# A language-model tower's scan phase: decays of two steps moved from SBUF to PSUM, a state sum moved ahead of other matmuls, and the phase's start and end reordered

## The chip, the cores and the metric

The kernel runs on 1 core of one Trainium2 chip. The metric is the device time of one execution in microseconds (us). Before the change it is 3369.89 us, the median of 3 runs (3367.42 to 3370.56).

## The reference, cut to what matters

A tower of two layers over 32 sequences of 256 tokens, model width 192. Layer 0: token embedding with a linear trace memory, an attention with fixed rotary scores, a mixed-width MLP. Layer 1: the block that this change touches, and a mixture of experts. The block, with K_SP = 7, D_INNER = 384, D_STATE = 16 and D_CONV = 4:

```python
xn = layernorm(x); x_gcn = xn @ gcn_w + gcn_b + conv7(xn)
xm, z = split(xn @ m_in_w); xm = silu(causal_conv4(xm))
dt, Bm, Cm = split(xm @ m_xproj_w); dt = softplus(dt @ m_dt_w + m_dt_b)
# for each channel d and state n:  h[t] = exp(dt[t]*A[d,n]) * h[t-1] + dt[t]*Bm[t,n]*xm[t,d]
y = einsum('lbdn,bln->bld', hs, Cm) + m_D * xm; y = y * silu(z); x_mamba = y @ m_out_w
gate = sigmoid(x_gcn @ gate_gcn_w + x_mamba @ gate_mamba_w + biases)
out = layernorm((gate * x_gcn + (1 - gate) * x_mamba) @ out_w + out_b + x)
```

## The kernel before, in words

The work goes through four phases, each over 16 blocks of 512 tokens (2 sequences). The scan phase is the third. Its functions run in parallel on the engines, one instruction queue each, and meet only in semaphores (an `Event` counts the completions of one kind of step; `at(i, n)` is its n-th of block i). The order on each queue is written out by hand in `body_pe`, `body_act`, `body_dve`, `body_gp` and `body_sp`, each called once per block. Blocks 1 to 14 come in loops or straight code with the same order; block 0 has no block behind it to finish (`back=False`), block 15 none ahead (`front=False`).

A block has 24 steps k. Three channel tiles of 128 channels, two sequences, and four groups of four states give them: one step scans 4 states x 32 channels on the partitions and 4 x 256 times along the free axis. Per step:

- `decay` (L1513, ACT): four exponentials of 128x255 (L1532) write the decay factors, and where the buffer's first column has been overwritten a `reset` (L1508) sets it to zero. `decay_buf` (L1503) gives the place: PSUM banks 0 and 1 or 2 and 3 in turn, or for the steps in `SPARE` a buffer in SBUF. `decay` waits until the last user of that place (`decay_before`, L91) is done: the product of that step on DVE or, for a step in `ON_POOL`, its scan. ACT issues it two steps ahead, a spare one three ahead.
- `dbx_step` (L808, POOL): dt*x times B (L819) into one of 6 buffers `hb` in SBUF, three steps ahead of the scan.
- `scan_dve` (L1965, DVE): the scan (L1970) of decay and dbx. It writes back over the decay, but for the steps in `ON_POOL` (5, 8, 13, 16) into `hb`.
- The product with C: `product_dve` (L1973, L1978) right after the scan, or for the steps in `ON_POOL` `hc_gp_step` on POOL (L822, L824).
- `state_sum` (L1309, PE): eight matmul records with a 0/1 matrix (L1319) add the states up in PSUM bank 4. After steps 7, 15 and 23 a channel tile is whole, and `y_dve` (L1959, L1962, the skip-add) on DVE takes it: the first after scan 8, the second after scan 16, the third after scan 0 of the next block.

Beside the steps a block i also does the front of block i+1 (transposes L1202, convolution in `conv_in` L1215, x and dt projections L1238 and L1245, softplus L1615 to L1625, dt L1927, u in `u_gp` L849, stores and spreads through DRAM by SP, L551 to L606) and the back of block i-1 (gcn L1261, mamba output L1282, gate L1295, fuse L835 to L847, output product L1305 and its copy `out_dve` L1942, layernorm, tail). The pieces that the change and the prediction name:

- The second gating product `yz_gp(.., 1)` (L833, POOL, k = 0, behind dbx 3) is awaited by `z_act(.., 2)` (L1596), behind which ACT does the eight normalisations `xn_act` (L1579) of block i+1, for PE's `transposes_c` at k = 2.
- Gate: `gate_pe` at k = 7 and 9 on PE, `gate_act` (L1646) at the same steps on ACT, behind the decay issued there.
- At k = 11 ACT does silu of the convolution, silu of z, tanh of the gate, and loads its function table twice; at k = 12 decay 14.
- Output: `out_pe` (L1299) at k = 17 ahead of state sum 17, but behind state sum 16, which waits for POOL's product 16. `out_dve` (L1935) after product 17 adds the residual and takes statistics; `var_o_dve` at k = 18. Then variance plus epsilon on ACT (`var_o_act`, k = 18), the power on POOL (`root_o` L790, k = 19), minus the root and the mean times it on ACT (`nb_o_act`, L1564 and L1567, k = 20), the normalisation on ACT (`onorm_act`, L1666, k = 21), and `tail_gp` (L796: times weight, plus bias at L802, plus residual at L806) on POOL at k = 22 and 23.
- PE's gcn matmuls of block i stand at k = 16 to 19 and 21 to 23 (`GCN_AT`), ahead of the state sum of the same step, the rest at k = 0 and 1 of the next block.
- Start: `front_dve`, `front_act`, `front_pe` of block 0; `norm_c(dve, 1)` (variance of block 1's rows) after dt, and `var_c_act`, `nb_c_act` of block 1 after the whole front; POOL's queue holds `rs_c_step` (L787) of blocks 0 and 1, then u of block 0, then dbx. SP stores tiles 0 and 1 of dt and u, then spreads part 0, stores tile 2, spreads part 1.
- End: after block 15 POOL does `diff_gp`, `fuse_gp`, `root_o` and three `tail_gp` steps.

## Time and profile before

| what | value |
|---|---|
| median of 3 runs | 3369.89 us (3367.42 to 3370.56) |
| profiled execution, its own time | 3367.34 us |
| its span, first to last instruction | 3365.4 us |
| mean granted TensorE clock | 0.889 |
| PE busy | 2788.3 us (83%) |
| POOL busy | 1984.5 us (59%) |
| DVE busy | 1857.8 us (55%) |
| ACT busy | 1560.0 us (46%) |

The engines are PE (TensorE matmuls), DVE (VectorE), ACT (ScalarE), POOL (GpSimd) and SP (which issues the DMAs). The busy shares are of the whole span; the scan phase is its middle half, and the last phase, the experts, is full of matmuls. In a timeline row stand the start in us from the span's start, the duration (of a run of like instructions together), the engine, the line, the operation, what it writes and reads, how many instructions, and in brackets how long the engine was idle before it and whose completion ended that. A granted clock of 1.00 is 2.4 GHz, 0.50 is 1.2 GHz. L12 is line 12 of the kernel. Matmuls are pipelined and their ends modelled.

### The profile page before, as it was taken

How to read it: one execution, taken by the hardware profiler on the slowest of the kernel's cores; microseconds unless marked ns; L12 is line 12 of the kernel's file. 1: busy time of each engine (PE TensorE's matmuls, PEld its weight loads, DVE VectorE, ACT ScalarE, POOL GpSimd, SP SyncE). 2: the span in 40 equal slices, each digit the busy share in tenths (PEclk: the TensorE clock that was granted, in tenths of full speed). 3: DMA queues.
4: the chain of work that ended last, by engine and by line, in shares of the span. 5: the costliest groups of instructions: out<-in, count | busy, mean ns of one | idle time of the engine just before them, and what ended most of it. 6: DMA issues, size and time to landing. Idle time of an engine off the chain costs nothing. (4 is left out here: it accounts for less than half of the span.)

```text
span 3365.4 us, 48904 instructions
## 1 busy us (share of the span) xinstructions
PE 2788.3 (83%) x13980; PEld 1708.6 (51%) x13981; DVE 1857.8 (55%) x2953; ACT 1560.0 (46%) x3453; POOL 1984.5 (59%) x1101
## 2 busy tenths in 40 slices
PE   3579999965988888888888888887646499999998
PEld 3457777631232332223322223232235499999998
DVE  2323332216988878888888888888647611111111
ACT  1212222225766666666676766766423233333332
POOL 5401111107889888888989889898648723323333
PEclk9859999976989989889899898998855599999999
DMA  4400000012333322333223332233023377777775
GB/s 118 111 16 15 14 14 14 5 43 93 105 108 102 101 93 77 107 105 107 86 75 105 107 107 95 76 106 108 25 99 101 109 172 163 163 160 164 163 160 118
DMA packets 169122, 320.32 MB, mean 95 GB/s; under 512 B 27716, under 2 KB 108189, under 8 KB 168774
## 3 DMA queue, kind: packets, MB, share of 16 engines
q1 hardware_dynamic: 140230, 286.95, 28.5%
q0 software_dynamic: 28800, 32.40, 5.3%
q8 instruction: 27, 0.44, 0.1%
q14 instruction: 65, 0.53, 0.0%
HBM read 247.28 MB, written 59.49 MB: 91 GB/s over the span
## 5 line engine op out<-in xcount | busy, mean ns | idle before, releaser
L819 POOL TENSOR_TENSOR arena<-arena 128x1024 f32<-128x1024 f32 x336 | 844.1, 2530 | 21.2 <-DMA arena<-u_scratch 18.8
L1970 DVE TENSOR_TENSOR_SCAN ps<-ps,arena 128x1024 f32<-128x1024 f32 x320 | 731.4, 2286 | 105.4 <-ACT ps L1532 78.0
L1532 ACT ACTIVATE ps<-arena,nega 128x255 f32<-128x255 f32 x1280 | 528.7, 458 | 13.1 <-DMA arena<-dt_scratch 13.1
L749 POOL DMA_INDIRECT out_dram<-arena x136 | 212.0, 1559 | 466.2 <-DMA out_dram<-arena 235.1
L1319 PE MATMUL ps<-arena,fold 128*32 128x256 f32 x3072 | 269.7, 429 | 218.8 <-DVE arena L1978 109.4
L1978 DVE TENSOR_TENSOR arena<-ps,arena 128x1024 f32<-128x1024 f32 x320 | 391.7, 1224 | 10.6
L1005 PE MATMUL ps<-arena 96*128 96x128 f32 x3264 | 388.9, 276 | 0.0
L1005 PEld LDWEIGHTS ps<-arena 96*128 96x128 f32 x3264 | 384.7, 193 | 0.0
L1261 PE MATMUL ps<-arena,wconv 128*96 128x512 f32 (+1 forms) x704 | 367.7, 651 | 2.0 <-ACT arena L1621 2.0
L1319 PEld LDWEIGHTS ps<-arena,fold 128*32 128x32 f32 x3072 | 64.4, 113 | 523.7 <-DVE arena L1978 238.9
L1467 ACT ACTIVATE arena<-ps 128x768 f32<-128x768 f32 x136 | 110.3, 811 | 454.2 <-PE ps L1005 454.2
L1021 PE MATMUL ps<-arena 128*128 x1632 | 287.4, 326 | 0.0
L1215 PE MATMUL ps<-arena,wcx 128*128 128x512 f32 x576 | 274.4, 613 | 11.6 <-ACT arena L1588 8.6
L1021 PEld LDWEIGHTS ps<-arena 128*128 128x128 f32 x1632 | 261.8, 190 | 0.0
L770 POOL TENSOR_TENSOR arena<-arena,exps_half 128x4 f32<-128x4 f32 x32 | 32.4, 1011 | 384.1 <-DVE arena L1875 384.1
L2016 DVE TENSOR_SCALAR arena<-ps,arena 128x192 f32<-128x192 f32 x136 | 56.8, 417 | 328.0 <-PE ps L1021 328.0
L1261 PEld LDWEIGHTS ps<-arena,wconv 128*96 128x96 f32 (+1 forms) x704 | 111.0, 176 | 209.7 <-issue 209.5
L1510 ACT ACTIVATE ps<-arena 128x4 f32<-128x4 f32 x320 | 53.9, 169 | 343.8 <-DVE arena L1978 341.5
L1970 DVE TENSOR_TENSOR_SCAN arena<-arena 128x1024 f32<-128x1024 f32 x64 | 207.0, 3235 | 0.0
L824 POOL TENSOR_TENSOR arena<-arena 128x1024 f32<-128x1024 f32 x64 | 150.3, 2348 | 75.8 <-DVE arena L1970 75.8
L1215 PEld LDWEIGHTS ps<-arena,wcx 128*128 128x128 f32 x576 | 104.1, 191 | 150.1 <-issue 124.0
L1157 PE MATMUL ps<-arena 96*128 96x512 f32 x384 | 170.0, 592 | 1.1 <-ACT arena L1485 1.1
(260 smaller groups left out, 4252.8 us busy)
## 6 DMA issues: line engine op xcount, KB each, us to landing
arena<-w_dram SPq DMA_DIRECT2D x136, 576.0 KB, 4.7
arena<-dt_scratch SPq DMA_DIRECT2D x96, 512.0 KB, 3.8
arena<-u_scratch SPq DMA_DIRECT2D x96, 512.0 KB, 5.1
arena<-bc_scratch SPq DMA_DIRECT2D x120, 256.0 KB, 3.7
arena<-slots_scratch SPq DMA_DIRECT2D x136, 97.0 KB, 3.4
dt_scratch<-arena SPq DMA_DIRECT2D x96, 128.0 KB
u_scratch<-arena SPq DMA_DIRECT2D x96, 128.0 KB
out_dram<-H SPq DMA_DIRECT2D x16, 384.0 KB, 2.6
```

The costliest lines, as they stand in the source:

```text
L749: gp.indirect_dma_start(out=out, out_offset=bass.IndirectOffsetOnAxis(ap=tok_s[j], axis=0), in_=ys[j], in_offset=None, compute_op=ALU.add) ...
L819: nc.gpsimd.tensor_tensor(quarters(hb[k % HRING]), quarters(ub[q % 2]), state_row(Bb[j][m], k), ALU.mult)\
L824: nc.gpsimd.tensor_tensor(quarters(hb[k % HRING]), quarters(hb[k % HRING]), state_row(Cb[j][k % GROUPS], k), ALU.mult)\
L1005: last = nc.tensor.matmul(ps[:, 2 * j + f // 3, (f % 3) * P:(f % 3 + 1) * P], w, xT[j][:, k, :], start=(k == 0), stop=(k == KT - 1))
L1021: ins = nc.tensor.matmul(ps[:, 5 + h, 0:D], hTs[h][:, f, :], w, start=(f == 0), stop=(f == FT - 1))
L1157: last = nc.tensor.matmul(ps[:, 6 + f % 2, :], w0[:, k, f * P:(f + 1) * P], x2T[:, k, :], start=(k == 0), stop=(k == KT - 1))
L1215: last = nc.tensor.matmul(ps[:, 5 + f, :], wcx[:, r, f * P:(f + 1) * P], xnT[j][0:P, k, :, tap:tap + SEQ], start=(r == 0), stop=(r == CTAP ...
L1261: last = nc.tensor.matmul(ps[0:KP, 7, :], wconv[0:rows, r, m * KP:(m + 1) * KP], xnT[j][0:rows, k, :, tap:tap + SEQ], start=(r == 0), stop ...
L1319: last = nc.tensor.matmul(ps[32 * s:32 * s + 32, 4, t0:t0 + SEQ], fold[:, :], quarter(hb[k % HRING], s), start=(m == 0), stop=(m == GROUPS ...
L1532: last = nc.scalar.activation(quarter(buf, s)[:, 1:SEQ], quarter(dtb[q % 2], s)[:, 1:SEQ], ACT.Exp, scale=nega[:, c:c + 1])
L1970: V.tensor_tensor_scan(out=buf if k in ON_POOL else da, data0=da, data1=buf, initial=0.0, op0=ALU.mult, op1=ALU.add).then_inc(scan.sem, 1)
L1978: V.tensor_tensor(quarters(hb[k % HRING]), quarters(decay_buf(k)), state_row(Cb[j][k % GROUPS], k), ALU.mult).then_inc(hc.sem, 1)
```

## The change

`SPARE` loses steps 5 and 8, so their decays go to the PSUM places like most others (they stay in `ON_POOL`, so their scans still write SBUF and POOL still does their products). State sums 7, 15 and 23 go first in their step on PE. `out_dve` goes from after product 17 to between scan 18 and product 18. `var_o_act`, `root_o` and `nb_o_act` each go one step later. At the phase's start the variance chain of block 1 follows that of block 0 directly, on DVE and on ACT, and SP's order becomes store, spread, store, spread, store. At its end the difference, the fuse and the tail of block 15 go from POOL to DVE.

```diff
--- before.py
+++ after.py
@@ -45,7 +45,7 @@
 HRING = 6
 DBX_AHEAD, DA_AHEAD = 3, 2
 ON_POOL = (5, 8, 13, 16)
-SPARE = (5, 8, 13, 16)
+SPARE = (13, 16)
 GCN_AT = {16: 4, 17: 1, 18: 4, 19: 2, 21: 2, 22: 3, 23: 3}
 GCN_TAIL = 19
 CONV_AT = {4: 4, 5: 1, 6: 4, 8: 3, 10: 3, 11: 3}
@@ -671,7 +671,13 @@
                 sp.dma_start(dst, d[name].partition_broadcast(P)).then_inc(s_wc2, 16)
 
             spread_bc(sp, 0, 0)
-            body_sp(sp, 0, 0)
+            for f in range(DT3):
+                store(sp, 0, f)
+                if f < 2:
+                    spread(sp, 0, f)
+            for q in range(2, QS):
+                spread(sp, 0, q)
+            spread_bc(sp, 1, 1)
             with sp.Fori(0, NB // 2 - 1) as ii:
                 for j in (1, 0):
                     body_sp(sp, 2 * ii + (1 if j else 2), j)
@@ -883,7 +889,7 @@
                     u_gp(gp, i + 1, 1 - j, 2)
                 if k == 19:
                     yz_gp(gp, i, j, 0)
-                if back and k == 19:
+                if back and k == 20:
                     root_o(gp, i - 1)
                 if back and k == 22:
                     tail_gp(gp, i - 1, 0)
@@ -928,11 +934,7 @@
             body_gp(gp, NB - 2, 0, front2=False)
             body_gp(gp, NB - 1, 1, front=False, front2=False)
             yz_gp(gp, NB - 1, 1, 1)
-            diff_gp(gp, NB - 1)
-            fuse_gp(gp, NB - 1)
             root_o(gp, NB - 1)
-            for n in range(3):
-                tail_gp(gp, NB - 1, n)
 
             for i in (0, 1):
                 root_d(gp, i, i)
@@ -1323,6 +1325,9 @@
         def body_pe(pe, i, j, front=True, back=True, front2=True):
             done = conv = 0
             for k in range(STEPS):
+                last_of_tile = k % (2 * GROUPS) == 2 * GROUPS - 1
+                if last_of_tile:
+                    state_sum(pe, i, k)
                 if k == 0:
                     z_proj(pe, i, j, 2)
                 if back:
@@ -1351,7 +1356,8 @@
                 n = GCN_AT.get(k, 0)
                 gcn(pe, i, j, done, done + n, front)
                 done += n
-                state_sum(pe, i, k)
+                if not last_of_tile:
+                    state_sum(pe, i, k)
 
         @block.tensor
         def _(pe):
@@ -1671,6 +1677,8 @@
             var_c_act(act, i)
             nb_c_act(act, i, j)
             xn_act(act, i, j, range(TPB))
+            var_c_act(act, i + 1)
+            nb_c_act(act, i + 1, 1 - j)
             xnT_act(act, i, j)
             xm_silu_act(act, i, j)
             exp_ln_table(act)
@@ -1715,15 +1723,15 @@
                     half_act(act, i - 1)
                 if front and k == 14:
                     softplus_act(act, i + 1)
-                if back and k == 18:
-                    var_o_act(act, i - 1)
                 if k == 18:
                     rs_x_act(act, i, j)
+                if back and k == 19:
+                    var_o_act(act, i - 1)
                 if k == 19:
                     gcn_act(act, i, 0)
                 if front and k in (20, 21):
                     z_act(act, i + 1, k - 20)
-                if back and k == 20:
+                if back and k == 21:
                     nb_o_act(act, i - 1)
                 if back and k == 21:
                     onorm_act(act, i - 1)
@@ -1770,8 +1778,6 @@
             nc.scalar.activation(nega[:, :], nega[:, :], ACT.Exp).then_inc(s_cact, 1)
             act.wait_ge(s_cset, 1)
             front_act(act, 0, 0)
-            var_c_act(act, 1)
-            nb_c_act(act, 1, 1)
             for k in range(DA_AHEAD):
                 decay(act, 0, k)
             body_act(act, 0, 0, back=False)
@@ -1929,6 +1935,7 @@
 
         def front_dve(dve, i, j):
             norm_c(dve, i)
+            norm_c(dve, i + 1)
             for f in range(2):
                 dt_dve(dve, i, f)
 
@@ -1948,6 +1955,27 @@
             for t in range(TPB):
                 last = V.bn_stats(stO[:, t, :], o[:, t, :])
             last.then_inc(st_o.sem, 1)
+
+        def fuse_dve(dve, i):
+
+            for ev in (mo_kept, gcn_kept, gt_ready):
+                dve.wait_ge(ev.sem, ev.at(i))
+            V.tensor_tensor(xg, xg, xmb[0:KP], ALU.subtract).then_inc(diff.sem, 1)
+            dve.wait_ge(diff.sem, diff.at(i))
+            dve.wait_ge(gt_half.sem, gt_half.at(i))
+            V.tensor_tensor(gate, gate, xg, ALU.mult).then_inc(fuse.sem, 1)
+            dve.wait_ge(fuse.sem, fuse.at(i, 1))
+            V.tensor_tensor(xmb[0:KP], gate, xmb[0:KP], ALU.add).then_inc(fuse.sem, 1)
+
+        def tail_dve(dve, i):
+
+            dve.wait_ge(on_o.sem, on_o.at(i))
+            V.tensor_tensor(o, o, n2w.unsqueeze(1).broadcast_to([P, TPB, D]), ALU.mult).then_inc(tail_o.sem, 1)
+            dve.wait_ge(tail_o.sem, tail_o.at(i, 1))
+            V.tensor_tensor(o, o, n2b.unsqueeze(1).broadcast_to([P, TPB, D]), ALU.add).then_inc(tail_o.sem, 1)
+            dve.wait_ge(tail_o.sem, tail_o.at(i, 2))
+            Hi = H[:, bass.ds(i * TPB, TPB), :]
+            V.tensor_tensor(Hi, Hi, o, ALU.add).then_inc(tail_o.sem, 1)
 
         def var_o_dve(dve, i):
             dve.wait_ge(st_o.sem, st_o.at(i))
@@ -1985,6 +2013,8 @@
                     y_dve(dve, i, j, k // 8 - 1)
                 if back and k == 0:
                     y_dve(dve, i - 1, 1 - j, 2)
+                if back and k == 18:
+                    out_dve(dve, i - 1, front)
                 if k not in ON_POOL:
                     product_dve(dve, i, j, k)
                 if front2 and k == 20:
@@ -1994,8 +2024,6 @@
                         dt_dve(dve, i + 1, 0)
                         dt_dve(dve, i + 1, 1)
                 if back:
-                    if k == 17:
-                        out_dve(dve, i - 1, front)
                     if k == 18:
                         var_o_dve(dve, i - 1)
 
@@ -2210,7 +2238,6 @@
             V.tensor_tensor(wcx[LOW:P, CTAPS:, :], wcx[LOW:P, CTAPS:, :], cwb[LOW:P, 1::2, :], ALU.mult)
             V.tensor_scalar(nega[:, :], nega[:, :], -1.0, None, ALU.mult).then_inc(s_cset, 1)
             front_dve(dve, 0, 0)
-            norm_c(dve, 1)
             body_dve(dve, 0, 0, back=False)
             with dve.Fori(0, NB // 2 - 2) as ii:
                 for j in (1, 0):
@@ -2219,8 +2246,10 @@
             body_dve(dve, NB - 2, 0, front2=False)
             body_dve(dve, NB - 1, 1, front=False, front2=False)
             y_dve(dve, NB - 1, 1, 2)
+            fuse_dve(dve, NB - 1)
             out_dve(dve, NB - 1, False)
             var_o_dve(dve, NB - 1)
+            tail_dve(dve, NB - 1)
 
             dve.wait_ge(tail_o.sem, tail_o.at(NB - 1))
             V.memset(sel5[:, TPB:TPB + 1, :], 0.0)
```

## Rows read from the trace of the kernel before

**Rows 1.** Windows: us, PE, PEld, DVE, ACT, POOL busy, granted clock, DMA share, GB/s.

```profile
871.50:2326.40 1454.90, 1232.82 (x4871) 433.33 (x4871) 1241.99 (x960) 969.69 (x2345) 1286.08 (x585) 0.91 0.29 97
...
1508.00:1512.00 4.00, 3.25 (x17) 2.11 (x18) 1.71 (x1) 4.00 (x13) 4.00 (x3) 0.50 0.06 12
```

**Rows 2.** Timeline of DVE, the block whose scan 0 starts at 1496.06.

```profile
1510.29 2.30 DVE L1970 TENSOR_TENSOR_SCAN ps<-ps,arena 128x1024 f32<-128x1024 f32 x1 [3.25 <-ACT ps L1532]
...
1517.22 3.52 DVE L1970 TENSOR_TENSOR_SCAN arena<-arena 128x1024 f32<-128x1024 f32 x1
...
1533.25 0.75 DVE L1962 SCALAR_TENSOR_TENSOR arena<-arena,vc,ps 128x512 f32<-128x512 f32 x1 [3.28 <-PE ps L1319]
...
1553.79 2.30 DVE L1970 TENSOR_TENSOR_SCAN ps<-ps,arena 128x1024 f32<-128x1024 f32 x1 [2.01 <-ACT ps L1532]
...
1574.11 1.39 DVE L1942 SCALAR_TENSOR_TENSOR arena<-H,arena,ps 128x192 f32<-128x192 f32 x4 [4.03 <-PE ps L1305]
...
1591.26 1.23 DVE L1978 TENSOR_TENSOR arena<-ps,arena 128x1024 f32<-128x1024 f32 x1
```

**Rows 3.** Timeline of ACT, the same block.

```profile
1504.86 0.60 ACT L1596 ACTIVATE arena<-ps 128x512 f32<-128x512 f32 x1 [2.95 <-POOL arena L833]
...
1589.90 0.85 ACT L1567 ACTIVATE arena<-arena 128x1 f32<-128x1 f32 x4
```

**Rows 4.** Timeline of POOL, the same block.

```profile
1503.56 1.27 POOL L833 TENSOR_TENSOR arena<-arena 128x512 f32<-128x512 f32 x1
...
1554.16 2.35 POOL L819 TENSOR_TENSOR arena<-arena 128x1024 f32<-128x1024 f32 x1
...
1561.21 6.74 POOL L819 TENSOR_TENSOR arena<-arena 128x1024 f32<-128x1024 f32 x2
1567.91 2.34 POOL L824 TENSOR_TENSOR arena<-arena 128x1024 f32<-128x1024 f32 x1
...
1596.62 1.81 POOL L802 TENSOR_TENSOR arena<-arena,wo 128x768 f32<-128x768 f32 x1 [1.46 <-ACT arena L1666]
```

**Rows 5.** Timeline of PE, the same block.

```profile
1508.75 0.47 PE L1202 MATMUL ps<-ident,arena 128*128 128x128 f32 x1 [4.49 <-ACT arena L1579]
...
1511.66 4.18 PE L1282 MATMUL ps<-arena,wmo 128*96 128x512 f32 x6
...
1532.54 0.64 PE L1319 MATMUL ps<-arena,fold 128*32 128x256 f32 x8
```

**Rows 6.** Groups by form, 781 to 2430 us: busy us, mean ns, idle before.

```profile
L1970 DVE TENSOR_TENSOR_SCAN ps<-ps,arena 128x1024 f32<-128x1024 f32 x320 | 731.4, 2286 | 105.4 <-ACT ps L1532 78.0 <-POOL arena L819 27.3
L1978 DVE TENSOR_TENSOR arena<-ps,arena 128x1024 f32<-128x1024 f32 x320 | 391.7, 1224 | 10.6
...
L1970 DVE TENSOR_TENSOR_SCAN arena<-arena 128x1024 f32<-128x1024 f32 x64 | 207.0, 3235 | 0.0
```

**Rows 7.** End of the phase: PE and POOL; a DVE group from its set-up.

```profile
2427.10 2.98 PE L1261 MATMUL ps<-arena,wconv 128*96 128x512 f32 x6
...
2450.45 2.33 POOL L845 TENSOR_TENSOR arena<-arena 96x1024 f32<-96x1024 f32 x1 [1.90 <-ACT arena L1655]
...
2468.19 1.80 POOL L802 TENSOR_TENSOR arena<-arena,wo 128x768 f32<-128x768 f32 x1 [3.09 <-ACT arena L1666]
...
L2210 DVE TENSOR_TENSOR wcx<-wcx,arena 64x768 f32<-64x768 f32 x1 | 1.0, 955 | 0.0
```

**Rows 8.** Start of the phase: dt on DVE, SP's store of u, first scan.

```profile
751.25 1.29 DVE L1927 SCALAR_TENSOR_TENSOR arena<-ps,arena 128x512 f32<-128x512 f32 x2 [41.32 <-ACT arena L1625]
...
764.74 1.16 SPq L578 DMA_DIRECT2D u_scratch<-arena  x2
...
781.46 2.30 DVE L1970 TENSOR_TENSOR_SCAN ps<-ps,arena 128x1024 f32<-128x1024 f32 x1 [27.34 <-POOL arena L819]
```

**Rows 9.** Timeline of PE in block 0: convolution records at either clock.

```profile
797.74 5.34 PE L1215 MATMUL ps<-arena,wcx 128*128 128x512 f32 x8 [0.80 <-ACT arena L1588]
...
805.63 3.70 PE L1215 MATMUL ps<-arena,wcx 128*128 128x512 f32 x8
```

## The prediction

> **What bounds the kernel now.** I read the stage windows first: the scan phase runs from 700 to 2474 us, and its 14 middle blocks take 1454.9 us, 103.9 us each, with DVE busy 85%, PE 85%, POOL 88% [rows 1]. Three engines near 85 to 88% and none full: no engine's rate is the bound, a loop through several is. So I read the timelines of one middle block, engine by engine (it starts with its scan 0 at 1496.06), and followed who waits.
>
> DVE waits in four places: before scan 3 (3.25 us, for ACT's decay), before the first skip-add (3.28, for PE's state sum 7), before scan 14 (2.01, for ACT) and before the output product (4.03, for PE) [rows 2]. ACT waits 2.95 us for POOL's second gating product, which ends at 1504.8 [rows 3, 4]. Behind that wait stand the z copy and the eight normalisations of the next block, and behind them PE's transposes, for which PE idles 4.49 us and which then run at granted clock 0.50, the 1.2 GHz level [rows 1, 5]. From there PE is busy without a gap until the last convolution of step 11, then come silu, two table loads and the decay for which scan 14 waits.
>
> This gives the loop, in three legs: **A**, from the end of product 21 (1592.48) through the last decay, the z copy and the normalisation of the output on ACT, then POOL's tail, two dbx steps and the gating product: 15.5 us. **B**, from the end of the gating product (1504.8) to scan 14 (1553.79): 49.0 us. **C**, from scan 14 to the end of product 21 (1592.48): 38.7 us [rows 2 to 4]. The sum is 103.2, this block's period; some blocks take a little longer, hence the mean of 103.9. A gain on an engine counts only if it lies on a leg.
>
> **The change, part by part.** The sum is made against the profiled execution, 3367.3 us (span 3365.4), which is 2.6 below the median of the runs.
>
> Decays 5 and 8 in PSUM. The trace has no scan that reads PSUM and writes SBUF. Above, I take the SBUF form at 3.24, below, the PSUM form at 2.29 [rows 6]. I take 2.29, since product L1978 reads and writes these same places and stays at 1.22 beside POOL [rows 6]. Now an SBUF scan and POOL's work exclude each other: two dbx steps beside scan 16 take 6.74 us, where one takes 2.35 [rows 4]. The edit frees DVE of 1.2 us at step 5 (3.52 now, [rows 2]) and POOL of some 2. Both lie in leg B, where PE sets the time and DVE has slack: worth 0 in a middle block. What covers it is PE's unbroken run from step 4 to 11; without that cover it would be worth 1.2. ACT loses depth: decay 6 now has only one scan (2.29) between product 4 and scan 6, just more than it needs, and decay 10 queues behind the gate copy of step 7, which waits for PE. From state sum 7 on that path is four gate products (3.6), copy (0.7) and decay (1.8), 6.1 us, where DVE's is the skip-add, scan 9 and product 9, 4.1: scan 10 waits some 2 us. That again falls before scan 14, where some 4 us of slack would be. Block 0 has little other work, so there I count the 1.1 us of its scan 5.
>
> The VectorE errata section of the Trainium skill's page "VectorE: DVE Perf Modes" speaks against this edit: it gives a PSUM source 120 fixed cycles where an SBUF source has 58. By it, an estimate, 32 scans would cost 62 cycles of 0.96 GHz more each, 2.1 us in all. The trace disagrees: the shortest SBUF scan took 2.36 us, the PSUM ones 2.29.
>
> State sums 7, 15, 23 first on PE. At step 7 the sum stands behind four gate products and starts at 1532.54 [rows 5]; ahead of them it would start near 1529, and the skip-add's 3.28 us wait goes. PE does the same work in the same time, so scan 14 doesn't move: 0. At step 23 the sum waits for product 23, and the three gcn matmuls that used to fill that time come after it. In middle blocks PE's 4.49 us idle takes them up. In the last block nothing does: three matmuls are six records, 2.98 us warm as in the row right behind, or 4.0 cold (six of 0.67) [rows 7, 9]. I take 3.3.
>
> Output product after scan 18. Scan 18 now covers 2.3 of the 4.03 us wait; its decay is long ready. Leg C shrinks by **2.3** [rows 2, 6]. What is left, 1.7, is PE's output product behind state sum 16 behind POOL's product 16, which starts 4.4 us after its scan (1567.91) [rows 4]; that is late next.
>
> Root and variance one step later, on ACT and POOL. The five small ACT instructions of the output's mean move from step 20, where ACT had room, to right before the normalisation: 1.05 us (the first about 0.2, the other four 0.85) [rows 3]. Behind them on ACT queue the normalisation, decay 0 and, for those, POOL's tail. POOL idled 1.46 us there [rows 4] and its own work isn't longer, so nothing covers it: leg A grows by **1.0**, and the wait before scan 3 grows from 3.25 to about 4.3. Bounds: 0, if POOL turned out to come later anyway; 2.3, a dbx step, if the root falls behind one that the tail then waits for. I take 1.0, the row nearest.
>
> Middle blocks: 14 x (1.0 - 2.3) = **-18.2**.
>
> Start. DVE's two variance chains run together, so that POOL's root for block 1 no longer waits until ACT has done everything else. ACT now waits for that root ahead of the transposes' copies: +1.2 for the whole front. But u(0) starts right after the first dt (751.25 + 1.2 + 0.65) and no longer behind that root. On SP, the store's u part issues at about 754.5 instead of 764.74 [rows 8]; spread 0 goes ahead of store 1, spread 1 ahead of store 2. DMA count and bytes stay, each spread still waits for its store to land. The first scan was 16.7 us behind that store (781.46), so it comes at 771.2: **-10.3** [rows 8]. Bounds: -8, if the loads of B and C rows collide with the spreads, -13, if the reordering on SP saves its 2.5 us too. I take the plain shift.
>
> End. Two fuse steps of 2.33 and three tail steps of 1.8 us on POOL [rows 7] go to DVE, which has nothing else then. The difference step is off the path (tanh is longer). DVE's nearest rows are 0.96 us for 768 elements and 1.22 for 1024 [rows 6, 7]: 2 x (2.33 - 1.22) + 3 x (1.80 - 0.96) = **-4.8**. The last block: -2.3 at scan 18, -0.4 elsewhere, +3.3 for the moved gcn: **+0.6**.
>
> Sum: -10.3 - 1.1 - 18.2 + 0.6 - 4.8 = -33.8, so 3333.5 profiled, and 3336 against the median.
>
> **Rivals.**
> 1. *DVE is the bound* and every freed wait counts: 3.28 + 1.2 + 2.3 = 6.8 per block, 95 us, and with both ends 3259. For it: DVE's 85%. Against it: DVE still waits for ACT at scans 3 and 14 behind PE's unbroken run.
> 2. *PE keeps its clock at 2.4 GHz.* After the 4.49 us idle the six records of the first mamba product take 4.18 us, where six of a warm convolution's 0.46 would be 2.8 [rows 5, 9]: 1.4 lost, and some 0.3 in state sum 2. The gcn moved behind sum 23 shortens that idle to some 3.5 us. If the clock stays, leg B loses 1.7: 24 us, 3312. Against: it opens a new idle of 2.9 us before sum 23.
> 3. *The later root eats scan 18's gain:* leg A grows by 2.3 instead of 1.0: 3354. For: POOL is 88% busy and in some blocks waits 2 us for the u spread just there.
> 4. *Slower: PE stays cold longer.* The idle before the transposes grows with leg A, and one of 2.9 comes before it. Eight convolution records take 5.34 us cold and 3.70 warm [rows 9], 1.64 apart, and if two such groups more run cold in each block, leg B grows by 3.3, 46 us in all: 3382. It decides from 2.9 us a block on, since 33.8 + 6.7 us have to be made up by 14 blocks. Against it: the clock is back before the first convolution.
> 5. *The change doesn't do what it says:* scans 5 and 8 still write SBUF and read one SBUF tile, and might still block POOL. Then block 0's 1.1 is gone and the rest stands: 3337. The section on who interferes with whom of the Trainium skill's page "SBUF — State Buffer" speaks against this rival: it has only scans with two SBUF inputs contend. The 1.22 us of L1978, one SBUF input, agrees.
>
> **How the numbers follow.** Forecast (legs as above) 0.53, 3325 to 3345; rival 1 0.06, rival 2 0.12, rival 3 0.15, rival 4 0.08, rival 5 0.06. The range reaches from rival 2 with the start's better bound and the last block's gcn hidden (3306, I say 3305) to rival 3 and a little over (3356); rivals 1 and 4 stay outside, 0.14. A measurement of this kernel can tell about 0.2%, 6.7 us, from no change. Faster by more: everything but rival 4 and 0.03 of rival 3 at its worst, 0.89. Same 0.03, slower 0.08.
>
> **What would show it.** In the changed profile: the first scan at about 771; scans 5 and 8 at 2.29, no wait before the first skip-add, but some 2 us before scan 10; scan 14 waiting 4 us instead of 2; 1.7 us or a little more before the output product; POOL's tail waiting over 2 us for the normalisation; a period near 102.6 on average; the tail steps on DVE at 0.96. A period of 97 would prove rival 1 and refute the loop. A normalisation that isn't what POOL's tail waits for, or a convolution at half clock, would show leg A or B wrong.

## The result, and the profile after

The changed kernel takes 3306.27 us, the median of 4 runs (3301.8 to 3307.89); the kernel before, run beside it, 3368.65. The ratio is 0.9813, with a 95% interval of 0.9801 to 0.9825: 1.9% faster. The forecast was 3336, with 3305 to 3356 as its range, so the time lies 1 us inside its lower edge, 30 us below the number. The profiled execution has a span of 3305.8 us, 59.6 shorter than before, at the same mean granted clock of 0.889.

Where the 59.6 us are, by three marks in both traces (first scan, third skip-add of a block, first statistics of the last phase):

| stretch | before | after | difference | forecast |
|---|---|---|---|---|
| first dt to first scan | 30.21 | 17.30 | -12.9 | -10.3 |
| block 0, scan 0 to scan 0 | 90.05 | 85.42 | -4.6 | -1.1 |
| 14 middle blocks, mean period | 103.92 | 101.16 | 14 x -2.76 = -38.7 | 14 x -1.3 = -18.2 |
| block 15, scan 0 to last skip-add | 100.84 | 99.14 | -1.7 | -2.7 |
| last skip-add to the last phase | 46.55 | 43.76 | -2.8 | +3.3 - 4.8 = -1.5 |
| the last phase, which nothing touches | 891.61 | 892.66 | +1.1 | 0 |

The forecast of the start holds +1.2 for the front, which lies ahead of the first dt; in the stretch of the first row alone it is -11.5. One trace says little below 2 us in the first two rows: in the nine traces whose kernels have the start of the changed kernel the first row is 17.3 to 19.6, and in the seven with its block 0 the second is 85.4 to 87.3.

The middle blocks gained twice what was forecast, 20 of the 26 us by which the two profiled spans miss it; start and block 0 have the rest. The windows view gives the same stretch as in [rows 1], its 14 middle blocks (columns as there):

```profile
854.00:2270.24 1416.24, 1231.23 (x4872) 433.27 (x4872) 1224.34 (x959) 969.68 (x2350) 1283.61 (x587) 0.91 0.30 100
```

PE and POOL are busy for as many microseconds as before (PE 1231 against 1233, POOL 1284 against 1286) and DVE for 17.7 less (its scans 5 and 8 are shorter), in a stretch 38.7 us shorter: on PE and POOL waits went and not work. Which waits, the timelines of the same middle block show, the one whose scan 0 now starts at 1462.94. First DVE, as in [rows 2]:

```profile
1478.17 2.30 DVE L1998 TENSOR_TENSOR_SCAN ps<-ps,arena 128x1024 f32<-128x1024 f32 x1 [4.25 <-ACT ps L1538]
...
1485.11 2.28 DVE L1998 TENSOR_TENSOR_SCAN arena<-ps,arena 128x1024 f32<-128x1024 f32 x1
...
1496.41 0.72 DVE L1990 SCALAR_TENSOR_TENSOR arena<-arena,vc,ps 128x512 f32<-128x512 f32 x1
...
1502.09 2.30 DVE L1998 TENSOR_TENSOR_SCAN ps<-ps,arena 128x1024 f32<-128x1024 f32 x1 [1.48 <-ACT ps L1538]
...
1520.12 2.30 DVE L1998 TENSOR_TENSOR_SCAN ps<-ps,arena 128x1024 f32<-128x1024 f32 x1 [4.30 <-ACT ps L1538]
...
1541.86 1.39 DVE L1949 SCALAR_TENSOR_TENSOR arena<-H,arena,ps 128x192 f32<-128x192 f32 x4 [2.96 <-PE ps L1307]
```

Scan 3 waits 4.25 us instead of 3.25; scan 5 takes 2.28; no wait stands before the skip-add; scan 10 waits 1.48, scan 14 4.30, the output product 2.96 where it was 4.03. Then the same block on ACT, with the stretch from the gating product to the copy of the transposes (L1594), and the small instructions ahead of the output's normalisation:

```profile
1472.74 0.60 ACT L1602 ACTIVATE arena<-ps 128x512 f32<-128x512 f32 x1 [3.95 <-POOL arena L839]
1473.24 3.18 ACT L1585 ACTIVATE arena<-H,arena 128x192 f32 x8
...
1478.68 1.66 ACT L1538 ACTIVATE ps<-arena,nega 128x255 f32<-128x255 f32 x4
1480.27 2.23 ACT L1594 ACTIVATE arena<-ps,vc 128x512 f32<-128x512 f32 x3
...
1560.33 0.85 ACT L1573 ACTIVATE arena<-arena 128x1 f32<-128x1 f32 x4
1561.21 1.86 ACT L1672 ACTIVATE arena<-arena 128x192 f32<-128x192 f32 x4
```

and on PE, to be read against [rows 5]:

```profile
1476.64 0.47 PE L1204 MATMUL ps<-ident,arena 128*128 128x128 f32 x1 [2.59 <-ACT arena L1585]
...
1479.55 2.97 PE L1284 MATMUL ps<-arena,wmo 128*96 128x512 f32 x6
...
1483.02 3.70 PE L1217 MATMUL ps<-arena,wcx 128*128 128x512 f32 x8
...
1536.38 0.64 PE L1321 MATMUL ps<-arena,fold 128*32 128x256 f32 x8 [2.95 <-POOL arena L830]
1536.95 4.55 PE L1307 MATMUL ps<-wout,arena 96*128 96x192 f32 x16
```

PE idles 2.59 us before the transposes instead of 4.49, and the convolution comes 6.38 us behind the first transpose, where it was 7.61 (1508.75 to 1516.36). The same reading in blocks 2 to 14, in the three legs of the prediction, whose sum is the period in every run:

| mean of blocks 2 to 14, us | period | leg A | leg B | leg C | first transpose to first convolution | PE idle before the first transpose |
|---|---|---|---|---|---|---|
| before | 104.08 | 15.58 | 48.98 | 39.52 | 7.72 | 4.37 |
| after | 101.26 | 16.70 | 47.53 | 37.02 | 6.60 | 2.30 |
| after - before | -2.82 | +1.12 | -1.45 | -2.50 | -1.12 | -2.07 |

Legs A and C moved as forecast (+1.0, -2.3). Leg B, forecast at 0, is the miss. Two later runs leave the middle blocks as they are in the changed kernel; they have periods of 101.13 and 100.96, so a difference of 0.3 us between two traces is not read.

### The profile page after: what moved, and what is told of

It is laid out like the page before. It is cut to its first block and busy times, and to the rows that moved or that the text cites. A ratio compares the mean times of both kernels' runs of the same rounds, so it can differ in the third digit from the quotient of the medians.

```text
span 3305.8 us, 48900 instructions
## 1 busy us (share of the span) xinstructions
PE 2786.7 (84%) x13980; PEld 1708.9 (52%) x13981; DVE 1842.2 (56%) x2959; ACT 1559.2 (47%) x3453; POOL 1962.9 (59%) x1095
## 5 line engine op out<-in xcount | busy, mean ns | idle before, releaser
L825 POOL TENSOR_TENSOR arena<-arena 128x1024 f32<-128x1024 f32 x336 | 823.0, 2467 | 23.3 <-DMA arena<-u_scratch 18.7
L1538 ACT ACTIVATE ps<-arena,nega 128x255 f32<-128x255 f32 x1408 | 581.9, 459 | 10.1 <-DVE arena L1998 7.4
L1263 PE MATMUL ps<-arena,wconv 128*96 128x512 f32 (+1 forms) x704 | 390.2, 685 | 1.7 <-ACT arena L1627 1.7
L1897 DVE TENSOR_TENSOR arena<-arena,ps 128x768 f32<-128x768 f32 x16 | 15.3, 954 | 277.5 <-PE ps L1137 277.5
L830 POOL TENSOR_TENSOR arena<-arena 128x1024 f32<-128x1024 f32 x64 | 150.1, 2345 | 32.6 <-DVE arena L1998 32.6
```

Source lines behind the costliest of these rows:

```text
L825: nc.gpsimd.tensor_tensor(quarters(hb[k % HRING]), quarters(ub[q % 2]), state_row(Bb[j][m], k), ALU.mult)\
L830: nc.gpsimd.tensor_tensor(quarters(hb[k % HRING]), quarters(hb[k % HRING]), state_row(Cb[j][k % GROUPS], k), ALU.mult)\
L1263: last = nc.tensor.matmul(ps[0:KP, 7, :], wconv[0:rows, r, m * KP:(m + 1) * KP], xnT[j][0:rows, k, :, tap:tap + SEQ], start=(r == 0), stop ...
L1538: last = nc.scalar.activation(quarter(buf, s)[:, 1:SEQ], quarter(dtb[q % 2], s)[:, 1:SEQ], ACT.Exp, scale=nega[:, c:c + 1])
```

## The experiments

The theory at first was rival 2 of the prediction: the gcn matmuls moved behind state sum 23 fill part of PE's idle time, PE's clock comes back sooner, and the way to the first convolution is shorter. Its rival: the edit of decays 5 and 8 did it. Each run was timed beside the kernel before; each ratio is known to 0.0009 to 0.0015, 3 to 5 us. The edits are to the changed kernel unless "before" is said. Period and legs are means of blocks 2 to 14 in us, read from the one profiled execution of the run, and the last column is from the first transpose to the first convolution.

| run | median, us | ratio to before, 95% | period | A | B | C | transpose to convolution |
|---|---|---|---|---|---|---|---|
| after | 3306.3 | 0.9813 [0.9801, 0.9825] | 101.26 | 16.70 | 47.53 | 37.02 | 6.60 |
| before, PE filled | 3376.2 | 1.0024 [1.0015, 1.0033] | 104.97 | 15.59 | 49.36 | 40.02 | 6.87 |
| gcn ahead of sum 23 | 3309.2 | 0.9821 [0.9806, 0.9835] | 101.51 | 16.72 | 47.84 | 36.95 | 6.91 |
| all sums back | 3317.8 | 0.9851 [0.9836, 0.9866] | 102.28 | 16.70 | 47.70 | 37.88 | 6.44 |
| decays 5, 8 back | 3333.9 | 0.9896 [0.9881, 0.9912] | 103.00 | 16.70 | 48.63 | 37.67 | 7.70 |
| before, copy first | 3363.3 | 0.9980 [0.9971, 0.9988] | 103.82 | 15.59 | 48.31 | 39.91 | 6.93 |
| decays 5, 8 back, copy first | 3320.4 | 0.9863 [0.9849, 0.9877] | 101.77 | 16.70 | 47.64 | 37.43 | 6.40 |
| output chain back | 3329.0 | 0.9885 [0.9870, 0.9899] | 102.26 | 15.57 | 46.96 | 39.73 | 6.01 |
| root early | 3298.1 | 0.9793 [0.9780, 0.9805] | 100.63 | 15.59 | 47.01 | 38.03 | 6.08 |
| SP order and end back | 3313.1 | 0.9833 [0.9818, 0.9848] | 101.13 | 16.72 | 47.32 | 37.08 | 6.39 |
| variance order back | 3313.1 | 0.9831 [0.9816, 0.9846] | 100.96 | 16.70 | 47.32 | 36.94 | 6.39 |
| output product ahead of sum 16 | 3279.3 | 0.9725 [0.9712, 0.9738] | 99.85 | 17.33 | 47.62 | 34.90 | 6.69 |
| the same, last gcn ahead | 3273.8 | 0.9720 [0.9704, 0.9735] | 99.09 | 17.06 | 47.48 | 34.55 | 6.55 |

**Filling PE's idle time, in the kernel before.**

```diff
                     if k == 2:
+                        if back:
+                            pe.wait_ge(o_kept.sem, o_kept.at(i - 2))
+                            pe.wait_ge(dt_kept.sem, dt_kept.at(i))
+                            pe.wait_ge(z_kept.sem, z_kept.at(i, 1))
+                            for _ in range(6):
+                                nc.tensor.matmul(ps[:, 5, :], wz[0][:, 0:P],
+                                                 xnT[j][0:P, 0, :, TAPS // 2:TAPS // 2 + SEQ], start=True, stop=True)
                         transposes_c(pe, i + 1)
```

> The kernel before the change, with one thing added: at step 2 PE runs six extra convolution-shaped matmuls (128x512) into bank 5, which the transposes overwrite, right before the transposes. Nothing else moves. In the kernel before, PE idled 4.16 us on average before the transposes and needed 7.7 us from the first transpose to the first convolution matmul; in the changed kernel the idle is 2.2 us and the stretch 6.4 us. Theory (the clock is what leg B gained): six matmuls take 2.8 us, so the idle falls to about 1.5 us, the transposes and the first mamba product run mostly at granted clock 1.00, the stretch falls to 6 to 6.5 us and the block period by 1.2 to 1.7 us: 14 x 1.2 to 1.7 = 17 to 24 us faster, about 3347. Rival (leg B is shorter because the sums were moved or POOL is freer, not because of the clock): the stretch stays 7.7 us and the time within 3 us of 3367, or a little slower if a filler delays the transposes.

It got slower, and the period grew by 0.9 us. The six matmuls are twelve records and took 5.4 us, not 2.8: the idle time was gone altogether, and the transposes came 0.8 us late. They and the first mamba product did run at granted clock 1.00 (records of 0.27 and 2.81 us). But PE then met another wait. The timeline of PE in this run, and the rows of ACT's in the same block:

```profile
1403.97 5.44 PE L1346 MATMUL ps<-arena,wz_wdt 128*128 128x512 f32 x12
1409.24 0.27 PE L1202 MATMUL ps<-ident,arena 128*128 128x128 f32 x1
...
1410.78 2.81 PE L1282 MATMUL ps<-arena,wmo 128*96 128x512 f32 x6
1413.65 0.64 PE L1319 MATMUL ps<-arena,fold 128*32 128x256 f32 x8
1416.11 3.71 PE L1215 MATMUL ps<-arena,wcx 128*128 128x512 f32 x8 [1.82 <-ACT arena L1595]
```

```profile
1408.29 1.65 ACT L1539 ACTIVATE ps<-arena,nega 128x255 f32<-128x255 f32 x4
...
1410.55 1.65 ACT L1539 ACTIVATE ps<-arena,nega 128x255 f32<-128x255 f32 x4
1412.14 0.19 ACT L1517 ACTIVATE arena<-arena 128x4 f32<-128x4 f32 x1
1412.23 1.69 ACT L1539 ACTIVATE arena<-arena,nega 128x255 f32<-128x255 f32 x4
1413.83 2.23 ACT L1595 ACTIVATE arena<-ps,vc 128x512 f32<-128x512 f32 x3
```

The convolution waits 1.82 us for ACT's copy of the transposes, and ahead of that copy on ACT's queue stand decays 3, 4 and 5. Decay 5 is the one with the target in SBUF. A spare decay is issued three steps ahead, in step 2 before the copy; one in PSUM two steps ahead, in step 3 behind it. So the edit of `SPARE` also takes 1.8 us of ACT out of leg B. In the kernel before, this wait was hidden, because PE at half clock arrived at the same moment:

```profile
1512.48 1.69 ACT L1532 ACTIVATE arena<-arena,nega 128x255 f32<-128x255 f32 x4
1514.08 2.23 ACT L1588 ACTIVATE arena<-ps,vc 128x512 f32<-128x512 f32 x3
```

ACT's copy ends at 1516.31, PE's convolution starts at 1516.36, and state sum 3, ahead of it on PE, started at 1515.77 with 0.57 to 0.59 us to the next start: two chains that meet within 0.1 us. No wait is shown.

**The state sums.** Two runs: in `body_pe`, `last_of_tile = k in (7, 15)`, so that the gcn matmuls of step 23 stand ahead of sum 23 again, and `last_of_tile = False`, all three back.

> The changed kernel with state sum 23 back behind the three gcn matmuls of its step; sums 7 and 15 stay first. Theory (clock): PE's idle before the transposes grows from 2.2 to about 4.2 us, they start at granted clock 0.50 again, and first transpose to first convolution takes 7.7 us instead of 6.4: 14 x 1.3 = 18 us slower. The last block gets back the gcn matmuls hidden, 2.6 us. Sum: about +15, 3322. Rival 1 (the sum's place itself counts, through the skip-add that it feeds): no wait in DVE before the third skip-add appears that it has not now, time +-0 less 2.6: 3304. Rival 2 (the two adjacent state sums 6 and 7 are what saves time on PE): unchanged by this edit, 3304 too, and the stretch stays 6.4.

> The changed kernel with all three state sums 7, 15, 23 back at the end of their steps. Theory: as the run with only sum 23 back, and in addition the 0.33 us per block that PE saves between the first convolution and the x projection (31.2 us instead of 31.5) is lost: 14 x 0.33 = 5 us. DVE's wait of some 3 us before the first skip-add returns and costs nothing by itself. About 3322 + 5 = 3327. Rival (the waits freed on DVE count): 14 x 3 = 42 us slower, 3346, with the wait before scan 14 unchanged at 4.3 us. Rival 2 (nothing in leg B hangs on the sums): 3304.

The theory fell here. With PE idle for 5.4 us before the transposes, more than in the kernel before, the way to the convolution is 6.91 and 6.44 us, not 7.7, and the first run is only 0.0008 of the ratio slower, 3 us, inside its interval. The moved gcn matmuls don't carry leg B's gain. With sums 7 and 15 back as well it is 12 us slower than the changed kernel: PE needs 31.51 us instead of 31.18 from the first convolution to the x projection, the 0.33 that was expected, and leg C is 0.9 longer. There PE's output product takes 4.55 us in each of the 13 blocks; it takes over 4 in 6 of 13 in the changed kernel and in 8 in each of the two other runs with its middle blocks. That the moved sums are why is not shown.

**Decays 5 and 8.**

```diff
-SPARE = (13, 16)
+SPARE = (5, 8, 13, 16)
```

> The changed kernel with decays 5 and 8 back in SBUF. Theory (PE's unbroken run sets leg B): scans 5 and 8 take 3.5 and 2.4 us again, scan 10 no longer waits, scan 14 waits a little less than its 4.3 us, and only block 0 loses 1.1 us; the middle periods stay at 101.2: +1 us, 3307.5. Rival (POOL, freed at scan 5, is what shortened the blocks): the period grows by 1 to 2 us, 14 to 28 us in all, 3320 to 3334.

The rival's number came: 28 us slower. But POOL isn't the main reason, as PE's timeline shows, in a block whose transposes ran at full clock:

```profile
1493.57 2.79 PE L1284 MATMUL ps<-arena,wmo 128*96 128x512 f32 x6 [0.53 <-ACT arena L1637]
1496.53 0.64 PE L1321 MATMUL ps<-arena,fold 128*32 128x256 f32 x8 [0.18 <-DVE arena L2006]
1498.99 1.56 PE L1217 MATMUL ps<-arena,wcx 128*128 128x512 f32 x3 [1.82 <-ACT arena L1594]
```

The same 1.82 us for ACT, and leg B is 48.61 to 48.68 in every block. To tell decay 5's place on ACT from what its scan does to POOL, the copy was moved ahead of it, and the decay left in SBUF, in both kernels:

```diff
-                    if ahead + 1 in SPARE:
+                    if ahead + 1 in SPARE and k != 2:
                         decay(act, i, ahead + 1)
...
                 if front and k == 2:
                     xnT_act(act, i + 1, 1 - j)
+                if k == 2:
+                    decay(act, i, 5)
```

> The kernel before the change with one move on ACT: at step 2 the copy of the transposes (2.23 us) goes ahead of decay 5 (1.79 us with its reset) instead of behind it; decay 5 stays in SBUF. Theory (the gate of leg B is ACT's queue: normalisations, decays 3, 4 and 5, then this copy, then the first convolution): the copy ends 1.8 us earlier. What then starts the convolution is PE itself, with its transposes, state sum 2 and the first mamba product: with PE at half clock as long as before, these end at the very same place (1516.34 against 1516.31), a gain of 0; with the clock as in the run with all sums back (first mamba product 2.92 us instead of 3.90) the stretch falls from 7.7 to 6.4 us. So between 0 and 1.3 us a block, I say 0.9: 14 x 0.9 = 13 us faster, 3354, and in every block the copy no longer ends last. Rival (POOL, which a scan with two SBUF sources holds up, sets the time): the scans 5 and 8 are as before, so 3367, with the first convolution still within 0.1 us of the old distance from the gating product in every block.

> The changed kernel with decays 5 and 8 back in SBUF as in the run that was 28 us slower than it, but with ACT's copy of the transposes ahead of decay 5. Theory (of these 28 us the place of decay 5 on ACT's queue is the largest part): PE alone now sets the first convolution, 6.5 us behind the first transpose instead of 7.7: 14 x 1.2 = 17 us and up to 2 in block 0 come back, 3315 to 3318. Rival (POOL or DVE held up by the scans with two SBUF sources): nothing comes back, 3334.

The changed kernel with its decays back gains 0.0033 of the ratio from this move alone, 11 us of the 28 (between the two profiled executions it is 18 of 30), and leg B falls from 48.63 to 47.64, all but 0.1 of the way to the changed kernel's 47.53. Rows of that run, on ACT and PE:

```profile
1585.53 2.24 ACT L1594 ACTIVATE arena<-ps,vc 128x512 f32<-128x512 f32 x3
...
1587.90 1.69 ACT L1538 ACTIVATE arena<-arena,nega 128x255 f32<-128x255 f32 x4
```

```profile
1584.64 2.95 PE L1284 MATMUL ps<-arena,wmo 128*96 128x512 f32 x6
1587.52 0.64 PE L1321 MATMUL ps<-arena,fold 128*32 128x256 f32 x8
1588.09 3.70 PE L1217 MATMUL ps<-arena,wcx 128*128 128x512 f32 x8
```

The copy ends 0.3 us before the convolution starts: PE sets it now. In the kernel before, the same move gives 0.2%, 7 us, where 13 were expected: leg B falls by 0.67, since PE arrives late in blocks where its clock is late (from 6.22 to 7.70 us behind the first transpose), and leg C gives 0.39 of it back. So 1.0 of the 1.45 us that leg B gained is shown to hang on decay 5's place on ACT's queue. The rest of what the SBUF decays cost, 12 us between the profiled executions and 17 by the ratios, was not taken apart. In the traces 7 of it lie in legs B and C of the middle blocks (period 101.77 against 101.26) and 3 in block 0. PE's output product is slow in 11 of 13 blocks there. And POOL, the rival, has a small part: in 9 of the 13 blocks PE waits 0.2 to 0.6 us for POOL's product 5 ahead of state sum 5, 0.24 on average, a wait that the changed kernel has in no block:

```profile
1596.20 0.64 PE L1321 MATMUL ps<-arena,fold 128*32 128x256 f32 x8 [0.23 <-POOL arena L830]
```

**The output chain.** Two runs: all of it back (`out_dve` behind product 17; variance, root and mean at 18, 19, 20), and only the second half back, with `out_dve` left behind scan 18:

```diff
-                if back and k == 19:
+                if back and k == 18:
                     var_o_act(act, i - 1)
...
-                if back and k == 21:
+                if back and k == 20:
                     nb_o_act(act, i - 1)
...
-                if back and k == 20:
+                if back and k == 19:
                     root_o(gp, i - 1)
```

> The changed kernel with the output product back behind product 17 and variance, root and mean one step earlier, all as before the change. Forecast's terms: leg C grows by 2.3 and leg A shrinks by 1.0, a net 14 x 1.3 = 18 us, and 2.3 more in the last block: 3326. Rival 1 (PE's output product is now later or earlier anyway, since its clock changed): the wait before the output product is 1.7 us on average now and would be 4.0; if PE's output product comes at full clock throughout it is 3.0 only, and the cost 14 x 0.3 = 4 us: 3311. Rival 2 (leg A isn't the loop): C +2.3 alone counts, 14 x 2.3 = 32 us, 3338.

> The changed kernel with the output product left between scan 18 and product 18, but variance, root and mean one step earlier, where they were before the change. The row of the changed kernel says that this can be had: the aggregate on DVE ends at 1545.98, ACT comes to that place at 1547.43. Theory: leg A shrinks by the five small ACT instructions, 1.05 us, PE's idle before the transposes falls from 2.2 to about 1.2 us: 14 x 1.05 = 15 us faster than the changed kernel, 3292, with the wait before scan 3 at 3.25 us instead of 4.25. Rival 1 (the root on POOL then stands in front of something that the chain needs, or waits for ACT): POOL waits for the variance at step 19 and gives it back, 3306. Rival 2 (PE keeps a cooler clock, since it idles less): the gain is under half, 3300.

The first is 24 us slower by the ratio: leg C +2.71, leg A -1.13, leg B -0.57. The second is 0.0020 of the ratio faster than the changed kernel, 7 us and barely clear of the noise (0.0018), with A at 15.59 as before the change. So the delay of the root was no necessary part of the change; it cost leg A the 1.1 us that the forecast gave it. Theory had said 3292, the rival with the cooler clock 3300, and 3298 came: of the 1.6 us gained in legs A and B leg C gave 1.0 back. PE's output product ran slow in 10 of 13 blocks, 4.59 us on average instead of 3.64, and DVE's wait for it grew from 1.59 to 2.43.

**The start and the end.** Two runs, each read in its own stretch. In one SP's old order (`body_sp(sp, 0, 0)`) and POOL's fuse and tail are back, in the other the variance chain of block 1.

> The changed kernel with two parts back that lie far from each other and are read each in its own stretch: SP's order at the start (store, store, spread, store, spread), and the fuse and tail of block 15 on POOL. Start, read from the first dt to the first scan, 17.3 us in the changed kernel and 30.2 before: theory, the variance chain gave 11.2 us of these 12.9 and SP's order 1.7, so about 19 here. Rival: the order on SP gave half or more, since each spread no longer queues behind a store of the next tile: 23 or more. End, read from the last skip-add to the first statistics of the last phase, 43.8 us now and 46.6 before, where the exposed gcn matmuls cost 2.6 of it: theory, without the DVE steps 43.8 + 2.3 + 2.5 = 48.6. Rival (out_pe or the tail wait for something else): 46.6 or less. Whole: 3306 + 1.7 + 4.8 = 3313.

> The changed kernel with the variance chain of block 1 back behind dt on DVE and behind the whole front on ACT; SP's new order stays. Theory: POOL's u of block 0 waits for the root of block 1 again, as before at 761.8, u is stored 11 us later, and the first scan comes 28 to 28.5 us behind the first dt instead of 17.3: 11 us slower, 3317. Rival (with u late, SP's new order overlaps nothing and the rest of the start hides it, or the spread of dt now goes first and saves more): 4 to 8 us.

From first dt to first scan it is 20.98 us with the old order on SP and 26.90 with the old variance order: 3.7 and 9.6 us worse than the 17.3 of the changed kernel's trace, and 3.0 and 8.9 worse than the mean of the nine traces with its start, 18.0. For the first, theory had said 19 and the rival 23 or more, and it came between. For the second, theory had said 11 us slower and the rival 4 to 8: it is 9 to 10 in this stretch and 6 in the whole time, by the ratio. SP's rows in the first of these and POOL's in the second:

```profile
753.76 1.16 SPq L578 DMA_DIRECT2D u_scratch<-arena  x2
755.03 1.60 SPq L578 DMA_DIRECT2D dt_scratch<-arena  x2
756.76 2.77 SPq L578 DMA_DIRECT2D u_scratch<-arena  x2
761.14 0.61 SPq L563 DMA_DIRECT2D arena<-dt_scratch  x1
```

```profile
764.87 1.64 POOL L793 TENSOR_TENSOR arena<-arena,exps_half 128x8 f32<-128x8 f32 x1 [49.79 <-ACT arena L1550]
766.47 2.49 POOL L867 TENSOR_TENSOR arena<-arena 128x512 f32<-128x512 f32 x2
```

The spread is issued only 0.9 us later in the old order (760.29 in the changed kernel), yet the scan 3.7 us later. From the issue of the first spread to the first scan it takes 11.3 to 11.9 us in the four traces with SP's old order, the kernel before among them, and 8.1 to 9.1 in the ten with the new one. That the stores of tile 1, issued ahead of that spread, are what holds it up fits this and is not shown apart. The end takes 49.31 us with POOL's steps against 43.76, 5.5 more; 5.0 of it are the five steps, the rest PE's output product, which took 5.33 us there and 4.74 in the changed kernel.

**A version that beats both kernels.** PE idles 2.95 us for POOL's product 16 and only then begins the output product. It needs nothing of state sum 16, so it can stand ahead of it, with the root early:

```diff
-                    if k == 17:
-                        out_pe(pe, i - 1, front)
...
                 done += n
+                if back and k == 16:
+                    out_pe(pe, i - 1, front)
                 if not last_of_tile:
                     state_sum(pe, i, k)
```

> As the run with variance, root and mean early (3298), and in addition PE's output product ahead of state sum 16 instead of behind it, where PE idles 2.95 us for POOL's product 16. Theory: out_pe then runs from about 1533.4 to 1536.3 or 1538, done before scan 18 ends, so DVE's wait before its output product (2.4 us there) goes and leg C shrinks by 1.7 to 2.4, of which PE's clock takes some back, as it took 0.8 of 1.5 in that run: 14 x 1.2 = 17 us, 3281. Rival 1 (the clock takes all of it back, since PE idles less): 3298. Rival 2 (a cold output product of 4.6 to 5.5 us now delays state sum 16 and with it what the sum's queue feeds): slower than 3298, with a wait before the second skip-add or dbx.

```profile
1618.34 4.94 PE L1263 MATMUL ps<-arena,wconv 128*96 128x512 f32 x8 [0.24 <-ACT arena L1627]
1623.12 2.77 PE L1307 MATMUL ps<-wout,arena 96*128 96x192 f32 x16
1626.26 0.64 PE L1321 MATMUL ps<-arena,fold 128*32 128x256 f32 x8 [0.36 <-POOL arena L830]
```

It is 2.75% faster than the kernel before. The output product now follows other matmuls without a gap, runs at 2.77 us in nearly every block (2.79 on average over 13, where it was 4.59 with the root early alone and 3.64 in the changed kernel), and is done before scan 18; DVE waits no longer for it. Leg C is 34.90. Leg A grew to 17.33, longer than with the root delayed, and POOL's tail waits only 0.2 us for the normalisation: POOL itself is the late one there. The last run adds `last_of_tile = k in ((7, 15, 23) if front else (7, 15))`.

> The fastest version so far (root early, output product ahead of state sum 16; 3279) with one thing more: in the last block alone, where no transposes follow, state sum 23 goes behind the three gcn matmuls of its step again, as before the change. Theory: from the last skip-add to the first statistics of the last phase it takes 2.6 us less (six records of 0.46 no longer stand between the skip-add and the first mamba product; the run with this order in every block took 41.7 where the changed kernel took 43.8), and the skip-add itself comes at most 0.5 us later: 2 us faster, 3277, less than a measurement of this size tells apart, but seen in the stretch. Rival: the skip-add, now behind these matmuls, comes 2.6 us later and nothing is gained.

From scan 0 of block 15 to the last phase it takes 135.1 us instead of 137.9: 2.8 less where 2 were expected; the skip-add comes 1.0 later and the stretch behind it is 3.8 shorter. The ratios, 0.9720 and 0.9725, can't be told apart.

## Why the prediction was right, and where it was wrong

That the time fell into the range is in part luck. Three terms came as worked out, leg A, leg C and the end. But the lower edge was set by rival 2 with the better start, a mechanism that the runs do not bear out, and it happens to take in a gain with another cause.

**Decays 5 and 8 in PSUM: "worth 0 in a middle block". Wrong; this is the step that failed.** The size of the scan was right (2.28 us in 32 of them, at the lower bound; rival 5 is refuted), and so were the wait before scan 10 (1.45 on average, "some 2"), and that before scan 14 (4.30, "4"). The view of the groups, with the forms kept apart:

```profile
L1998 DVE TENSOR_TENSOR_SCAN arena<-arena 128x1024 f32<-128x1024 f32 x32 | 112.3, 3508 | 0.0
...
L1998 DVE TENSOR_TENSOR_SCAN arena<-ps,arena 128x1024 f32<-128x1024 f32 x32 | 72.9, 2279 | 0.1
```

The shortest SBUF scans of before took 2.36 us, these 2.28. The 62 cycles more for a PSUM source, by the VectorE errata section of the Trainium skill's page "VectorE: DVE Perf Modes", are not seen in them. The mistake was in the cover. "What covers it is PE's unbroken run from step 4 to 11" looked at DVE's and POOL's work alone. The decay itself is 1.8 us of ACT, issued in step 2 ahead of the copy of the transposes, for which that unbroken run waits to begin. The prediction counted what ACT loses by the shorter lead, but not what the decay passes on ACT's queue: a decay whose lead falls from three steps to two is moved past the copy. The edit as a whole is worth 28 us by the run without it, and 11 of these (18 of 30 between the profiled executions) by the place of this one decay; what makes up the others stays open.

**State sums first: 0.** Right for the waits: the 3.28 us before the skip-add went and bought nothing by itself. Wrong by 12 us for the whole: two sums back to back save PE 0.33 us a block, and leg C is 0.9 us shorter with the edit, for which PE's output product, slow in 13 of 13 blocks without it, is the likely reason. The exposed gcn matmuls in the last block cost 2.6 us (from the skip-add to their end, 2369.38 to 2374.80 against 2427.24 to 2430.08), forecast 3.3; in two runs whose twelve records took 7.26 us instead of 5.56 they cost 4.3:

```profile
2369.24 5.56 PE L1263 MATMUL ps<-arena,wconv 128*96 128x512 f32 x12
```

**Output product after scan 18: -2.3 on leg C.** Right: -2.50 between the kernels and 2.71 by undoing it together with the root's move; the wait that is left is 1.6 on average, forecast 1.7, and PE's product behind state sum 16 is what is late, as was said.

**Root one step later: +1.0 on leg A.** Right: +1.12, the wait before scan 3 at 4.24 ("about 4.3"). Rival 3 would have had 2.3.

**Start: -10.3.** Measured -12.9 behind the first dt, the better bound; the traces with the same start give 10.6 to 12.9. The front did get longer, though the first dt stands at the same place in both traces (751.28 against 751.25): ACT's copy of the transposes starts 3.02 us behind the first of them instead of 1.98, because the variance chain of block 1 stands ahead of it on ACT, and from block 0's first statistics to the first dt it takes 43.66 us instead of 42.97. The phase began 0.66 earlier, which hides that. So the term of +1.2 was 0.7 on the whole: 1.0 for the wait, less 0.4 because the convolution, 36 records, took 17.82 us instead of 18.21. PE's last transpose and ACT's rows in the changed kernel:

```profile
717.53 0.42 PE L1205 MATMUL ps<-ident,arena 128*128 128x128 f32 x1
```

```profile
718.27 0.85 ACT L1558 ACTIVATE arena<-arena 128x1 f32<-128x1 f32 x4
719.03 2.23 ACT L1594 ACTIVATE arena<-ps,vc 128x512 f32<-128x512 f32 x3
```

SP's order, counted at 0 with 2.5 in the bound, gave some 3 of the gain. Rows of the changed kernel against [rows 8]:

```profile
752.04 2.49 POOL L867 TENSOR_TENSOR arena<-arena 128x512 f32<-128x512 f32 x2 [34.04 <-DVE arena L1933]
```

```profile
753.56 1.16 SPq L578 DMA_DIRECT2D u_scratch<-arena  x2
...
760.29 0.61 SPq L563 DMA_DIRECT2D arena<-dt_scratch  x1
```

```profile
768.58 2.30 DVE L1998 TENSOR_TENSOR_SCAN ps<-ps,arena 128x1024 f32<-128x1024 f32 x1 [16.01 <-POOL arena L825]
```

Block 0 gained 4.6 where 1.1 was counted (2.8 to 4.6 in the traces with the same block 0). With decays 5 and 8 back it takes 90.33 again, and 88.54 with the copy ahead of decay 5: some 1.8 are the same decay ahead of the same copy, the rest was not taken apart.

**End: -4.8.** Right: the steps measured -5.0 by undoing them; they take 0.96 and 1.22 us, as the nearest rows said:

```profile
2396.40 1.22 DVE L1968 TENSOR_TENSOR arena<-arena 96x1024 f32<-96x1024 f32 x1
...
2410.14 0.96 DVE L1973 TENSOR_TENSOR arena<-arena,wo 128x768 f32<-128x768 f32 x1 [4.47 <-ACT arena L1672]
```

**The rivals.** Rival 1, DVE as the bound, would have shown a period of 97: refuted. Rival 2 gave nearly the right time (3312) for a reason that the runs do not bear out. PE does leave its half clock sooner (the first mamba product takes 3.51 us on average instead of 3.87), but with the gcn matmuls back ahead of sum 23 and an idle of 5.4 us it takes 3.50 and nearly all of the gain stays, and filling the idle time alone shortened nothing. What brings the clock back sooner is not known. Rival 3 did not come: leg A grew by 1.1, not by 2.3. Nor did rival 4, and rival 5 is refuted by the 2.28 us of the scans.

## What to carry to other kernels

Before a gain is put at nothing because a busy engine covers it, look at what that engine's run starts with, and whether the moved work stands ahead of that. When an instruction's lead changes by a step, write down what it passes on its own in-order queue; here 1.8 us of decay passed one copy, and with it went 1 us in each block. And where two chains arrive within 0.1 us of each other, the trace shows no wait for either: name both. In the kernel before, making PE faster alone, by extra matmuls that made the transposes 0.8 us late, gave nothing (a wait of 1.82 us for ACT came up) and freeing ACT's copy alone gave 7 us; with decays 5 and 8 back in the changed kernel, where PE is the faster of the two, the same freeing gave 11. No run did both in the kernel before.

## What the runs showed of the chip

PE's clock took back part of what was saved. The move that only shortened a chain on ACT (root early) gained 1.6 us in legs A and B and lost 1.0 in leg C, where the same 16 records of the output product take 2.88 us at a granted clock of 1.00, 4.55 at 0.62 on average and 5.49 at 0.50, the 1.2 GHz level. In the kernel before with its idle time filled, PE had 5.4 us more work in each block, and the output product took 5.49 us in 6 of blocks 2 to 14, where it had taken over 5 in one. The mean granted clock of the middle blocks was 0.91 before, after, with the root early and with the output product ahead of sum 16; in the filled run it was 0.93. The one edit that took this away put the output product directly behind other matmuls instead of behind an idle time of 3 us: 2.79 us on average, at 1.00 in all 13 blocks. Here the matmuls on the path were better placed behind work than behind a wait.

A load behind stores on SP's queue cost more than its issue: with the stores of the next tile ahead of the first spread, 11.3 to 11.9 us pass from the spread's issue to the first scan, and 8.1 to 9.1 without them.
